# Exponent rows of two heads formed by TensorE for the first sample's layer 1 and the last sample's layer 3

## The chip, the cores and the metric

The kernel runs on one core of a Trainium2 chip. The metric is device time in microseconds (us). The kernel before took 2969.06 us as the median of three runs (2968.53 to 2969.58 us). Its trace comes from one further execution, recorded by the hardware profiler; all stretches and durations below are from that one.

## The reference

Four graph layers run one after the other on 32 samples of 512 nodes with 256 channels, each with a normalisation ahead and a residual behind. One adjacency matrix (512 x 512) serves all samples. Layers 1 and 3 are graph attention layers (GAT) with four heads of 64 channels; layer 0 is single-head and layer 2 multi-head attention over queries and keys. Layer 1 is shown, layer 3 differs in its parameters only.

```
h = relu(layernorm(x))
q = (h @ W).reshape(B, N, H, D)                 # B 32, N 512, H 4, D 64
e_src, e_dst = q . a_src, q . a_dst             # (B, N, H) each
e = e_src[:, :, None, :] + e_dst[:, None, :, :] # (B, N, N, H)
e = where(e >= 0, e, 0.2 * e)
e = where(adj > 0, e, NEG_INF)
attn = softmax(e, axis=2)
x = x + elu(einsum('bijh,bjhd->bihd', attn, q).reshape(B, N, H * D))
```

The kernel does not form `e` and its exponent element by element. The exponent of a leaky ReLU of a sum is the larger of two products, one factor of which belongs to the row node and one to the column node. So a weight is max(row value, column scale) times adjacency, and a second column factor goes into the values. The row values are `grow`: for each head one number for each of the 512 nodes, each number wanted in all 128 partitions.

## The kernel before

Samples go through the four layers as a software pipeline written out in full. In slot n the engines work on sample a = n (layer 0, then the preparation of layer 1), b = n - 1 (the aggregation of layer 1, then layer 2 up to its weights) and c = n - 2 (the rest of layer 2, then layer 3); three sets of buffers serve the three. Each engine has its own queue, whose order is the order of the calls in its `slot` function, and the engines meet through semaphores. The first slot (`first`) and the last ones have fewer samples in flight: slot 1 holds samples 1 and 0, slot 33 holds only sample 31 in layers 2 and 3.

A GAT layer g of one sample goes through these steps:
- ScalarE writes the exponents `grow` [128, head, tile] (L505, `gat_row_exp`) and the column scales `gval` (L512, L514).
- TensorE transposes `grow` into a bank of PSUM, 16 rows (head, tile) of 128 nodes (L1045, `gat_rows`). VectorE copies them to `growT` (L730, `gat_rows_out`).
- SP's queue writes `growT` to DRAM (L316), waits for that, and loads the rows back into all 128 partitions by two transfers of 512 KB: heads 0 and 1 into `qT`, heads 2 and 3 into `hT` (L320, `spread`).
- VectorE forms the weights of a head in four instructions (L743, `gat_weights`), one for each tile of 128 nodes: the row (in `qT` or `hT`) against `gval`, times the adjacency `adjT`, into `pA` (heads 0, 2) or `pB` (heads 1, 3). Ahead of head 0 it waits for both transfers (`r_loaded`, 32).
- POOL multiplies the values with their factor (L371, `gat_values`). TensorE aggregates (L1058, `gat_aggregate`, 32 pairs of half-width matmuls for each head). VectorE normalises (L755, L757). ELU and residual follow (L531, L523, L538, L383, L767).

Head 2 reuses the buffer of head 0, so its weights wait for the aggregation of head 0 (`gagg_ready`).

In the middle of the run the work of the other two samples stands between these steps on each queue. VectorE's queue at slot 1 holds, between the copy of the rows and head 0, only the statistics of sample 1 (L635, L644), and the shift of that norm (L652) after the first instruction of head 1. In slot 33 nothing stands between the copy of the rows and head 0.

Of the kernel before, what the change touches and what calls it, by code (L numbers as in the profile page):

```python
# [5 lines left out]
def gnn_stack_kernel(nc, x, adj, W1, W2, W3, gat1_W, gat1_a, Wq, bq, Wk, bk, Wv, bv, Wo, bo,  # L6
# [11 lines left out]
    P = 128  # L18
    HALF = P // 2
    B, N, C = x.shape  # L20
    NT = N // P
# [14 lines left out]
    with ctx:  # L36
        def sb(name, shape, dt=f32):
            return ctx.enter_context(nc.sbuf_tensor(name, shape, dt))


        ident = sb("ident", [P, P])
# [17 lines left out]
        def sets(name, shape):  # L59
            return [sb(f"{name}{s}", shape) for s in range(SETS)]  # L60
# [22 lines left out]
        grow = sets("grow", [P, H, NT])  # L83
# [9 lines left out]
        gat_p = [[pA[s], pB[s]] for s in range(SETS)]  # L93

        gat_r = [[qT[s][:, 0, :], qT[s][:, 1, :], hT[s][:, 0, :], hT[s][:, 1, :]] for s in range(SETS)]
# [12 lines left out]
        ps = ctx.enter_context(nc.psum_tensor("ps", [P, 8, 512], f32))  # L108

        def sem(name):  # L110
            return ctx.enter_context(nc.semaphore(name))
# [57 lines left out]
        def per_gat(name, per=1):  # L169
            return {g: Signal(f"{name}_{g}", per) for g in (1, 3)}  # L170
# [43 lines left out]
        rT_out = per_gat("rT_out")  # L214
        r_written = per_gat("r_written", 16)
        r_loaded = per_gat("r_loaded", 32)
        gP_ready = per_gat("gP_ready", H)
        gagg_ready = per_gat("gagg_ready", H)
        grinv = per_gat("grinv", H)
# [402 lines left out]
        def _(dve):  # L622
# [109 lines left out]
            def gat_weights(w, g, h, *ts):  # L732
                if w is None:
                    return
                s = w.s
                if ts[0] == 0:
                    if h == 0:
                        r_loaded[g].wait(dve, w, 32)
                        gval_ready[g].wait(dve, w, 1)
                    if h >= 2:  # L740
                        gagg_ready[g].wait(dve, w, h - 1)
                for t in ts:
                    last = nc.vector.scalar_tensor_tensor(  # L743
                        out=gat_p[s][h % 2][:, t, :], in0=gat_r[s][h],
                        scalar=gval[s][:, 1, t, h:h + 1], in1=adjT[:, t, :], op0=ALU.max, op1=ALU.mult)
                if ts[-1] == NT - 1:
                    last.then_inc(gP_ready[g].sem, 1)
# [193 lines left out]
        def _(pe):  # L941
# [99 lines left out]
            def gat_rows(w, g):  # L1041
                if w is None:
                    return
                grow_ready[g].wait(pe, w)
                nc.tensor.transpose(ps[0:H * NT, BANK[f"RT{g}"], 0:P], grow[w.s][:, :, :].rearrange("p h t -> p (h t)"),  # L1045
                                    ident[:, :]).then_inc(rT_ready[g].sem, 1)

            def gat_aggregate(w, g, h):
                if w is None:
                    return  # L1050
                s = w.s
                gvals_ready[g].wait(pe, w, h + 1)
                gP_ready[g].wait(pe, w, h + 1)
                for t in range(NT):
                    for j in range(NT):
                        for half in range(2):
                            lo, hi = half * HALF, (half + 1) * HALF
                            last = nc.tensor.matmul(  # L1058
                                ps[lo:hi, BANK[f"G{g}.{h}"], t * DV:(t + 1) * DV],
                                gat_p[s][h % 2][:, j, t * P + lo:t * P + hi],  # L1060
                                vals[s][:, j, h * DV:(h + 1) * DV],
                                start=(j == 0), stop=(j == NT - 1))
                last.then_inc(gagg_ready[g].sem, 1)
# [72 lines left out]
            def slot(a, b, c, d):  # L1136
# [14 lines left out]
                qx_ready[3].wait(pe, c, 1); aggregate0(a, 0); gat_max_across(c, 3); transposed(b, 2, 1)  # L1151
                weights_transposed0(a, 2); weights_transposed0(a, 3); gat_max_spread(c, 3)
                transposed(b, 2, 2); aggregate0(a, 1); transposed(b, 2, 3); gat_rows(c, 3); aggregate0(a, 2)
                pT0_dve.wait(pe, a, 2); qk_columns(b, "QT", 0); aggregate0(a, 3); qk_columns(b, "KT", 0)
                qk_columns(b, "QT", 1); qk_columns(b, "KT", 1)
# [17 lines left out]
                pT2_act[1].wait(pe, b, 1); weights_transposed2(b, 0, 3)  # L1173
                pT2_dve[0].wait(pe, b, 1); weights_transposed2(b, 2, 0)
                gexp_ready[1].wait(pe, a, 2); weights_transposed2(b, 2, 1); gat_rows(a, 1)
                gat_aggregate(c, 3, 2)
                pT2_act[0].wait(pe, b, 2); gat_aggregate(c, 3, 3)
# [84 lines left out]
```

## Time and profile before

| | |
|---|---|
| median of three runs | 2969.06 us (2968.53 to 2969.58) |
| the profiled execution | 2968.62 us |
| its span | 2966.8 us |
| TensorE matmuls busy | 2859.6 us (96%) |
| VectorE busy | 2128.6 us (72%) |
| ScalarE busy | 1681.5 us (57%) |
| POOL busy | 827.2 us (28%) |
| mean share of the DMA engines on queue q1 | 10.6% |
| loads of rows, `qT` and `hT` | 64 each, 512 KB; median 4.0 and 4.9 us from issue to landing |

The span is what lies between the first and the last instruction of the profiled execution; 1.8 us of its time lie around it. A busy share is a mean over the whole span: it tells nothing of a stretch in which the pipeline fills or drains. Matmuls are pipelined and their ends are modelled. PEclk is TensorE's granted clock as a share of 2.4 GHz.

### The profile page before, as it was taken

How to read it: one execution, taken by the hardware profiler on the slowest of the kernel's cores; microseconds unless marked ns; L12 is line 12 of the kernel's file. 1: busy time of each engine (PE TensorE's matmuls, PEld its weight loads, DVE VectorE, ACT ScalarE, POOL GpSimd, SP SyncE). 2: the span in 40 equal slices, each digit the busy share in tenths (PEclk: the TensorE clock that was granted, in tenths of full speed). 3: DMA queues.
4: the chain of work that ended last, by engine and by line, in shares of the span. 5: the costliest groups of instructions: out<-in, count | busy, mean ns of one | idle time of the engine just before them, and what ended most of it. 6: DMA issues, size and time to landing. Idle time of an engine off the chain costs nothing.

```text
span 2966.8 us, 67544 instructions
## 1 busy us (share of the span) xinstructions
PE 2859.6 (96%) x27366; PEld 2006.1 (68%) x27366; DVE 2128.6 (72%) x5596; ACT 1681.5 (57%) x3554; POOL 827.2 (28%) x917
## 2 busy tenths in 40 slices
PE   5899999999999999999999999999999999999974
PEld 3667776767767667767667767666767666767653
DVE  4567877777877776877777877777787776787663
ACT  2546656556656655656655656655655655665642
POOL 2132222233222233232233222323222323232221
PEclk8999999999999999999999999999999999999987
DMA  3011011111011101011101011101011101001100
GB/s 101 9 36 37 30 44 44 29 38 40 28 44 44 37 30 44 23 44 44 38 29 44 23 44 44 44 23 44 25 43 44 44 23 44 32 28 37 37 16 29
DMA packets 58838, 109.86 MB, mean 37 GB/s; under 512 B 5568, under 2 KB 41408, under 8 KB 58528
## 3 DMA queue, kind: packets, MB, share of 16 engines
q1 hardware_dynamic: 58032, 104.61, 10.6%
q8 instruction: 218, 3.57, 0.5%
q0 software_dynamic: 496, 0.92, 0.3%
q14 instruction: 92, 0.75, 0.1%
HBM read 88.21 MB, written 17.30 MB: 36 GB/s over the span
## 4 chain that ended last, share of the span: by engine, by line
PE 78%; DVE 12%; POOL 6%; issue 2%; ACT 1%; DMA 1%; POOLq 0%; DVEq 0%; SPq 0%; ACTq 0%
PE ps L957 19%; PE ps L1058 11%; PE ps L1084 8%; PE ps L963 8%; PE ps L1093 8%; PE ps L1120 8%; PE ps L1014 8%; PE ps L948 4%; POOL rstd L361 3%; DVE stats L635 3%; POOL xc L411 2%; DVE pB L743 2%; PE ps L1002 2%; DVE nb L652 1%; DVE hn L819 1%
## 5 line engine op out<-in xcount | busy, mean ns | idle before, releaser
L383 POOL TENSOR_TENSOR qx<-qx,xc 128x512 f32<-128x512 f32 x128 | 163.4, 1277 | 883.8 <-ACT qx L523 883.8
L635 DVE BATCH_NORM_STATS2 stats<-xc 128x6 f32<-128x256 f32 x384 | 134.6, 413 | 328.5 <-POOL xc L393 264.1
L1058 PEld LDWEIGHTS ps<-vals,pA 128*64 128x64 f32 x8192 | 258.9, 140 | 73.9 <-issue 73.9
L442 ACT ACTIVATE hn<-xc,nb,rstd 128x256 f32<-128x256 f32 x384 | 209.1, 592 | 164.8 <-DVE nb L652 161.8
L1058 PE MATMUL ps<-vals,pA 128*64 128x65 f32 x8192 | 271.3, 225 | 21.5 <-DVE pA L743 21.5
L957 PE MATMUL ps<-wgat,hT 128*128 128x264 f32 x1024 | 273.1, 401 | 4.6 <-ACT hT L451 4.6
L1058 PE MATMUL ps<-vals,pB 128*64 128x65 f32 x8192 | 265.3, 223 | 4.4 <-DVE pB L743 4.3
L1058 PEld LDWEIGHTS ps<-vals,pB 128*64 128x64 f32 x8192 | 251.0, 138 | 20.9 <-issue 20.9
L451 ACT COPY hT<-ps 128x1024 f32<-128x1024 f32 x128 | 129.7, 1013 | 227.8 <-PE ps L948 223.6
L1084 PE MATMUL ps<-qx,qT 64*128 64x512 f32 x1024 | 249.8, 615 | 1.1 <-DVE hn L757 0.9
L358 POOL TENSOR_SCALAR rstd<-mv 128x4 f32<-128x4 f32 x160 | 74.9, 468 | 611.0 <-DVE mv L644 611.0
L1014 PE MATMUL ps<-vals,pB 128*128 128x256 f32 x1024 | 243.1, 381 | 1.1 <-ACT vals L463 1.1
L948 PE MATMUL ps<-ident,hn 128*128 128x128 f32 x1024 | 202.0, 285 | 40.0 <-ACT hn L442 34.1
L1120 PE MATMUL ps<-pX,vals 128*64 128x512 f32 x512 | 233.6, 599 | 2.3 <-DVE pA L796 2.3
L963 PE MATMUL ps<-hT,wqkvo 128*128 128x512 f32 x512 | 231.5, 595 | 0.8 <-ACT hT L451 0.8
L993 PE MATMUL ps<-hT,qT 128*128 128x512 f32 x512 | 228.3, 599 | 1.1 <-ACT qT L457 1.1
L948 PEld LDWEIGHTS ps<-ident,hn 128*128 128x128 f32 x1024 | 134.1, 143 | 134.2 <-issue 53.4
L957 PEld LDWEIGHTS ps<-wgat,hT 128*128 128x128 f32 x1024 | 183.5, 194 | 55.5 <-issue 26.5
L1014 PEld LDWEIGHTS ps<-vals,pB 128*128 128x128 f32 x1024 | 190.6, 191 | 38.9 <-issue 14.8
L743 DVE SCALAR_TENSOR_TENSOR pA<-qT,gval,adjT 128x512 f32<-128x512 f32 x256 | 189.9, 784 | 18.2 <-DMA hT<-r_dram 18.0
L361 POOL TENSOR_TENSOR rstd<-rstd,minus_half 128x4 f32<-128x4 f32 x160 | 192.4, 1203 | 13.3
L743 DVE SCALAR_TENSOR_TENSOR pB<-qT,gval,adjT 128x512 f32<-128x512 f32 x256 | 185.0, 744 | 0.0
(141 smaller groups left out, 6103.5 us busy)
## 6 DMA issues: line engine op xcount, KB each, us to landing
qT<-r_dram SPq DMA_DIRECT2D x64, 512.0 KB, 4.0
hT<-r_dram SPq DMA_DIRECT2D x64, 512.0 KB, 4.9
x_in<-in_x SPq DMA_DIRECT2D x32, 512.0 KB, 3.9
out_x<-xc SPq DMA_DIRECT2D x32, 512.0 KB, 3.0
pX<-in_adj SPq DMA_DIRECT2D x1, 1024.0 KB, 8.0
r_dram<-growT SPq DMA_DIRECT2D x64, 8.0 KB, 1.3
pX<-in_L_gnn_W SPq DMA_DIRECT2D x2, 256.0 KB, 4.7
pA<-in_L_gnn_a POOLq DMA_DIRECT2D x8, 64.0 KB, 9.6
```

The costliest lines, as they stand in the source:

```text
L361: nc.gpsimd.tensor_tensor(rstd[s][:, :], rstd[s][:, :], minus_half[:, :], ALU.pow).then_inc(rstd_ready[norm].sem, 1)
L635: last = nc.vector.bn_stats(stats[s][:, t, :], src[:, t, :])
L743: last = nc.vector.scalar_tensor_tensor(out=gat_p[s][h % 2][:, t, :], in0=gat_r[s][h], scalar=gval[s][:, 1, t, h:h + 1], in1=adjT[:, t, :] ...
L948: last = nc.tensor.transpose(ps[:, bank + k, t * P:(t + 1) * P], hn[s][:, t, k * P:(k + 1) * P], ident[:, :])
L957: last = nc.tensor.matmul(at, src[w.s][:, k, t * P:(t + 1) * P], wt[:, k, 0:width], start=(k == 0), stop=(k == KT - 1))
L963: last = nc.tensor.matmul(ps[:, bank + m, :], wt[:, k, m * P:(m + 1) * P], hT[w.s][:, k, :], start=(k == 0), stop=(k == KT - 1))
L993: last = nc.tensor.matmul(ps[:, BANK[f"E{t}"], :], qT[s][:, k, t * P:(t + 1) * P], hT[s][:, k, :], start=(k == 0), stop=(k == KT - 1))
L1014: last = nc.tensor.matmul(rows_in(BANK["A"])[:, t, :], pB[s][:, t, j * P:(j + 1) * P], vals[s][:, j, 0:C], start=(j == 0), stop=(j == NT - 1))
L1058: last = nc.tensor.matmul(ps[lo:hi, BANK[f"G{g}.{h}"], t * DV:(t + 1) * DV], gat_p[s][h % 2][:, j, t * P + lo:t * P + hi], vals[s][:, j, h ...
L1084: last = nc.tensor.matmul(ps[:, BANK[f"S{p}.{t}"] + hh, :], qT[s][at, p, t * P:(t + 1) * P], kT[s][at, p, :], start=True, stop=True)
L1093: last = nc.tensor.transpose(ps[:, BANK[f"PT{h}.{t}"], j * P:(j + 1) * P], prob2[w.s][h][:, t, j * P:(j + 1) * P], ident[:, :])
L1120: last = nc.tensor.matmul(ps[hh * D:(hh + 1) * D, BANK[f"G2.{p}"], :], vals[s][:, j, h * D:(h + 1) * D], probT2[s][h][:, :, j * P:(j + 1) ...
```

## The change

For two (sample, layer) pairs, sample 0 in layer 1 and sample 31 in layer 3, the rows of heads 0 and 1 are also formed by TensorE: it transposes a column of `grow` that is broadcast over 128 columns, so that a tile of 128 nodes comes out alike in all partitions of a PSUM bank. Four transposes make a row; a semaphore `r_by_pe` counts the rows. VectorE reads `in0` of heads 0 and 1 from that bank, and waits for `r_by_pe` ahead of each of these heads, for the two transfers only ahead of head 2. The transfers are still made in full. In all other pairs nothing changes.

```diff
--- before.py
+++ after.py
@@ -214,6 +214,12 @@
         rT_out = per_gat("rT_out")
         r_written = per_gat("r_written", 16)
         r_loaded = per_gat("r_loaded", 32)
+
+        BY_PE = {(0, 1): (1, 3), (B - 1, 3): (1, 0)}
+        r_by_pe = sem("r_by_pe")
+
+        def lone(w, g):
+            return list(BY_PE).index((w.c, g)) if (w.c, g) in BY_PE else None
         gP_ready = per_gat("gP_ready", H)
         gagg_ready = per_gat("gagg_ready", H)
         grinv = per_gat("grinv", H)
@@ -734,14 +740,18 @@
                     return
                 s = w.s
                 if ts[0] == 0:
+                    if lone(w, g) is not None and h < 2:
+                        dve.wait_ge(r_by_pe, 2 * lone(w, g) + h + 1)
+                    elif h == (0 if lone(w, g) is None else 2):
+                        r_loaded[g].wait(dve, w, 32)
                     if h == 0:
-                        r_loaded[g].wait(dve, w, 32)
                         gval_ready[g].wait(dve, w, 1)
                     if h >= 2:
                         gagg_ready[g].wait(dve, w, h - 1)
+                row = ps[:, BY_PE[w.c, g][h], :] if lone(w, g) is not None and h < 2 else gat_r[s][h]
                 for t in ts:
                     last = nc.vector.scalar_tensor_tensor(
-                        out=gat_p[s][h % 2][:, t, :], in0=gat_r[s][h],
+                        out=gat_p[s][h % 2][:, t, :], in0=row,
                         scalar=gval[s][:, 1, t, h:h + 1], in1=adjT[:, t, :], op0=ALU.max, op1=ALU.mult)
                 if ts[-1] == NT - 1:
                     last.then_inc(gP_ready[g].sem, 1)
@@ -1044,6 +1054,13 @@
                 grow_ready[g].wait(pe, w)
                 nc.tensor.transpose(ps[0:H * NT, BANK[f"RT{g}"], 0:P], grow[w.s][:, :, :].rearrange("p h t -> p (h t)"),
                                     ident[:, :]).then_inc(rT_ready[g].sem, 1)
+                if lone(w, g) is None:
+                    return
+                for h in range(2):
+                    for t in range(NT):
+                        last = nc.tensor.transpose(ps[:, BY_PE[w.c, g][h], t * P:(t + 1) * P],
+                                                   grow[w.s][:, h, t:t + 1].broadcast_to([P, P]), ident[:, :])
+                    last.then_inc(r_by_pe, 1)
 
             def gat_aggregate(w, g, h):
                 if w is None:
```

TensorE's queue at the end of the prologue and the start of slot 1 (sample 0's layer 1 and sample 1's layer 0), before:

```order
L957 MATMUL ps<-wgat,hT 128x264 x8
L1032 MATMUL ps<-ident,dm 4x128
L1038 MATMUL ps<-ident,dmax 128x4
L1045 MATMUL ps<-ident,grow 16x128
L1058 MATMUL ps<-vals,pA 64x65 x32
L948 MATMUL ps<-ident,hn 128x128 x8
L1058 MATMUL ps<-vals,pB 64x65 x32
```

The same place in the changed kernel, whose lines are numbered 10 to 17 higher here:

```order
L967 MATMUL ps<-wgat,hT 128x264 x8
L1042 MATMUL ps<-ident,dm 4x128
L1048 MATMUL ps<-ident,dmax 128x4
L1055 MATMUL ps<-ident,grow 16x128
L1061 MATMUL ps<-ident,grow 128x128 x8
L1075 MATMUL ps<-vals,pA 64x65 x32
L958 MATMUL ps<-ident,hn 128x128 x8
L1075 MATMUL ps<-vals,pB 64x65 x32
```

Eight transposes are new, between the transpose that the DMA path needs and the first aggregation; the rest keeps its order.

VectorE's queue at the same place, with what each instruction waits for, before:

```order
L730 COPY growT<-ps 16x128 [waits rT_ready_1]
L635 BN_STATS stats<-x_in 128x6 [waits x_loaded1,setup_ok]
L635 BN_STATS stats<-x_in 128x6 x3
L644 BN_AGGR mv<-stats 128x2 [waits stats_ok_0]
L644 BN_AGGR mv<-stats 128x2 x3
L743 SCALAR_TENSOR_TENSOR pA<-qT,gval,adjT 128x512 [waits gval_ready_1,r_loaded_1]
L743 SCALAR_TENSOR_TENSOR pA<-qT,gval,adjT 128x512 x3
L743 SCALAR_TENSOR_TENSOR pB<-qT,gval,adjT 128x512
L652 SCALAR_TENSOR_TENSOR nb<-mv,rstd 128x4 [waits rstd_ready_0]
L743 SCALAR_TENSOR_TENSOR pB<-qT,gval,adjT 128x512 x3
```

And in the changed kernel, whose lines are 6 to 10 higher here:

```order
L736 COPY growT<-ps 16x128 [waits rT_ready_1]
L641 BN_STATS stats<-x_in 128x6 [waits x_loaded1,setup_ok]
L641 BN_STATS stats<-x_in 128x6 x3
L650 BN_AGGR mv<-stats 128x2 [waits stats_ok_0]
L650 BN_AGGR mv<-stats 128x2 x3
L753 SCALAR_TENSOR_TENSOR pA<-ps,gval,adjT 128x512 [waits gval_ready_1,r_by_pe]
L753 SCALAR_TENSOR_TENSOR pA<-ps,gval,adjT 128x512 x3
L753 SCALAR_TENSOR_TENSOR pB<-ps,gval,adjT 128x512 [waits r_by_pe]
L658 SCALAR_TENSOR_TENSOR nb<-mv,rstd 128x4 [waits rstd_ready_0]
L753 SCALAR_TENSOR_TENSOR pB<-ps,gval,adjT 128x512 x3
```

No instruction moves; the source of heads 0 and 1 is a bank of PSUM, and the wait for the transfers is gone from here.

VectorE's queue at the end (sample 31, layer 3), before:

```order
L730 COPY growT<-ps 16x128 [waits rT_ready_3]
L743 SCALAR_TENSOR_TENSOR pA<-qT,gval,adjT 128x512 [waits gval_ready_3,r_loaded_3]
L743 SCALAR_TENSOR_TENSOR pA<-qT,gval,adjT 128x512 x3
L743 SCALAR_TENSOR_TENSOR pB<-qT,gval,adjT 128x512 x2
L755 RECIPROCAL rinv<-ps 128x4 [waits gagg_ready_3]
L757 TENSOR_TENSOR hn<-ps,rinv 128x4x64 [waits grinv_3]
L743 SCALAR_TENSOR_TENSOR pB<-qT,gval,adjT 128x512 x2
L743 SCALAR_TENSOR_TENSOR pA<-hT,gval,adjT 128x512 [waits gagg_ready_3]
L743 SCALAR_TENSOR_TENSOR pA<-hT,gval,adjT 128x512 x3
```

And in the changed kernel:

```order
L736 COPY growT<-ps 16x128 [waits rT_ready_3]
L753 SCALAR_TENSOR_TENSOR pA<-ps,gval,adjT 128x512 [waits gval_ready_3,r_by_pe]
L753 SCALAR_TENSOR_TENSOR pA<-ps,gval,adjT 128x512 x3
L753 SCALAR_TENSOR_TENSOR pB<-ps,gval,adjT 128x512 [waits r_by_pe]
L753 SCALAR_TENSOR_TENSOR pB<-ps,gval,adjT 128x512
L765 RECIPROCAL rinv<-ps 128x4 [waits gagg_ready_3]
L767 TENSOR_TENSOR hn<-ps,rinv 128x4x64 [waits grinv_3]
L753 SCALAR_TENSOR_TENSOR pB<-ps,gval,adjT 128x512 x2
L753 SCALAR_TENSOR_TENSOR pA<-hT,gval,adjT 128x512 [waits gagg_ready_3,r_loaded_3]
L753 SCALAR_TENSOR_TENSOR pA<-hT,gval,adjT 128x512 x3
```

The wait for the transfers has moved from head 0 to head 2, past the eight multiplications of heads 0 and 1 and the norm of head 0.

## Rows read from the trace of the kernel before

**Rows 1.** The page: the chain that ended last, by engine.

```profile
PE 78%; DVE 12%; POOL 6%; issue 2%; ACT 1%; DMA 1%; POOLq 0%; DVEq 0%; SPq 0%; ACTq 0%
```

**Rows 2.** Waits of VectorE: total us, times, longest; whole span, then 2830 to 2865.

```profile
DVE pA L743 <- DMA hT<-r_dram: 18.0, 3, 6.7
...
DVE pA L743 <- DMA hT<-r_dram: 6.7, 1, 6.7
```

**Rows 3.** The chain in order of time: start, us, what; both places.

```profile
66.65 4.70 DMA hT<-r_dram
...
78.00 1.90 PE ps L948 x8
...
2936.92 4.86 DMA hT<-r_dram
...
2950.15 3.21 PE ps L1058 x64
```

**Rows 4.** Timeline, first place: start, us, engine, line, what, [idle before, releaser].

```profile
64.26 0.27 PE L1045 MATMUL ps<-ident,grow 128*16 128x128 f32 x1 [0.82 <-ACT grow L505]
...
66.30 0.38 DVE L644 BATCH_NORM_AGGREGATE mv<-stats 128x2 f32<-128x6 f32 x4
...
67.23 1.04 POOL L361 TENSOR_TENSOR rstd<-rstd,minus_half 128x4 f32<-128x4 f32 x1
71.38 2.74 DVE L743 SCALAR_TENSOR_TENSOR pA<-qT,gval,adjT 128x512 f32<-128x512 f32 x4 [4.70 <-DMA hT<-r_dram]
...
74.26 3.73 PE L1058 MATMUL ps<-vals,pA 128*64 128x65 f32 x64 [9.73 <-DVE pA L743]
...
78.04 2.74 DVE L743 SCALAR_TENSOR_TENSOR pA<-hT,gval,adjT 128x512 f32<-128x512 f32 x4 [1.20 <-PE ps L1058]
...
86.49 2.09 PE L1058 MATMUL ps<-vals,pA 128*64 128x65 f32 x64
...
100.30 0.66 PE L1002 MATMUL ps<-ident,pA 128*128 128x128 f32 x4 [0.20 <-ACT pA L473]
```

**Rows 5.** Timeline, second place, the last sample's layer 3.

```profile
2934.59 0.28 PE L1045 MATMUL ps<-ident,grow 128*16 128x128 f32 x1 [0.73 <-ACT grow L505]
...
2934.90 0.28 DVE L730 COPY growT<-ps 16x128 f32<-16x128 f32 x1 [0.63 <-PE ps L1045]
...
2935.52 1.77 POOL L371 TENSOR_TENSOR vals<-qx,gval 128x256 f32<-128x256 f32 x3
...
2941.80 2.74 DVE L743 SCALAR_TENSOR_TENSOR pA<-qT,gval,adjT 128x512 f32<-128x512 f32 x4 [6.62 <-DMA hT<-r_dram]
...
2944.69 3.32 PE L1058 MATMUL ps<-vals,pA 128*64 128x65 f32 x64 [9.82 <-DVE pA L743]
...
2949.93 2.73 DVE L743 SCALAR_TENSOR_TENSOR pA<-hT,gval,adjT 128x512 f32<-128x512 f32 x4
...
2953.95 3.73 DVE L743 SCALAR_TENSOR_TENSOR pB<-hT,gval,adjT 128x512 f32<-128x512 f32 x4
...
2955.30 1.84 POOL L383 TENSOR_TENSOR qx<-qx,xc 128x512 f32<-128x512 f32 x1 [18.00 <-ACT qx L523]
```

**Rows 6.** Lines L743 and L812, whole span: ns min/median/max, first and last start.

```profile
L743 DVE SCALAR_TENSOR_TENSOR pA<-qT,gval,adjT x256: 715/746/1121, 71.4 to 2943.8; 128x512 f32<-128x512 f32 x128
...
L812 DVE TENSOR_TENSOR qT<-ps,qx x64: 678/682/692, 159.3 to 2902.9; 128x512 f32<-128x512 f32 x64
```

**Rows 7.** Timeline, 95 to 97 us, POOL and VectorE.

```profile
95.06 1.26 POOL L383 TENSOR_TENSOR qx<-qx,xc 128x512 f32<-128x512 f32 x1 [4.39 <-ACT qx L523]
...
95.98 0.69 DVE L661 CUSTOM_DVE_ANT_0 pA<-ps,mask_pos 128x512 f32<-128x512 f32 x1 [0.92 <-PE ps L993]
```

**Rows 8.** Stretches of 1 us: width, busy shares (counts) by engine, PEclk, DMA, GB/s.

```profile
66.00:67.00 1.00, 0.00 (x0) 0.00 (x0) 0.54 (x5) 0.00 (x0) 1.00 (x3) 0.78 0.00 0
...
80.00:81.00 1.00, 1.00 (x34) 1.00 (x36) 0.97 (x4) 0.95 (x1) 0.00 (x0) 0.90 0.00 0
...
2937.00:2938.00 1.00, 0.00 (x0) 0.00 (x0) 0.00 (x0) 0.00 (x0) 0.30 (x1) 0.58 0.42 98
```

## The prediction

> **What bounds the kernel now.** I read the page's chain first, then the waits, then the chain and the timeline around the two places that the diff names. The chain that ended last is 78% TensorE, with DMA at 1% [rows 1]: in the long middle of the program a row loaded by DMA is hidden. The waits of VectorE say the same in another way: of the 64 loads of exponent rows (32 samples, two GAT layers) only three made VectorE idle, 18.0 us together [rows 2]. One of the three, 6.7 us near 2862 us, belongs to the layer 3 of the sample before the last; the diff leaves it alone. The other two are the diff's two places: 4.70 us at 71.4 us, first sample, layer 1 [rows 4], and 6.62 us at 2941.8 us, last sample, layer 3 [rows 5]. There the pipeline is filling or draining and no other sample has work for the engines: TensorE sits idle for 9.73 us and 9.82 us until VectorE has built the weights of head 0 [rows 4, 5]. Both loads stand in the chain themselves, 4.70 us and 4.86 us [rows 3], so these idle times are time of the whole program.
>
> **What goes, first place.** The first multiplication for head 0 (L743) no longer waits for the two loads but for four transposes on TensorE. What is late next? VectorE has its own queue ahead of it: the statistics of sample 1 (L635, L644), which run from the row copy to 66.68 us [rows 4]. The eight new transposes stand behind the one of `gat_rows`, which starts at 64.26 us and takes 0.27 us [rows 4]. Eight transposes at the low clock took 1.90 us in the chain here [rows 3], so all of them are done by 64.53 + 1.90 = 66.43 us, before VectorE is free. The full 4.70 us goes. TensorE does the added work in time in which it was idle, so it costs nothing; without that cover it would be 8 x 0.24 us.
>
> **What goes, second place.** Here VectorE has nothing else to do: its row copy ends at 2934.90 + 0.28 = 2935.18 us, and the wait of 6.62 us begins [rows 5]. The transpose of `gat_rows` ends at 2934.87 us [rows 5]; four transposes took 0.66 us in another stage [rows 4], so the first row stands in PSUM at about 2935.53 us, and some 0.05 us later VectorE begins. That is 0.4 us of the old wait kept, 6.2 us gone. At the low clock four take half of 1.90 us, and 5.9 us would go. The second row's four transposes run beside the multiplications of head 0.
>
> **The moved wait.** The wait for the loads now stands ahead of head 2. Queued behind it are the rest of heads 2 and 3 and their norms, and TensorE's last two aggregations wait for those. It costs nothing if the loads land first. Head 2 began at 78.04 us; 4.70 us earlier is 73.3 us, and the loads landed at 71.35 us [rows 3, 4]: 2.0 us to spare. At the second place it is 2949.93 - 6.2 = 2943.7 us against 2941.78 us: 1.9 us to spare [rows 3, 5]. The two DMA issues and the write before them stay as they were on SP's queue, as the copy that they wait for is not moved.
>
> Another wait might come up behind head 0: the shift of sample 1's norm (L652) stands after head 1's first multiplication, needs POOL's result, and POOL ends it at 67.23 + 1.04 = 68.27 us [rows 4]. VectorE gets there at 66.7 + 5 x 0.67 = 70.0 us. 1.7 us to spare.
>
> **Reading PSUM.** Sixteen multiplications take one input from PSUM now. No row shows this form. From SBUF alone it takes 746 ns; a product of one PSUM and one SBUF tensor of the same size takes 682 ns [rows 6]. I take the second, as it is the same pair of memories: 0.06 us less each, four on the path at each place, 0.5 us together. On the other side I keep the same step upwards, +0.5 us. The Trainium skill speaks against the saving: "VectorE: DVE Perf Modes", section "The TRN2 errata", gives a fixed part of 120 cycles for a PSUM source and 58 for SBUF at 0.96 GHz, some 65 ns more each, so that this term would be +0.5 us and the time an estimated 2958.7 us; the rows here go the other way, 682 ns against 746 ns.
>
> A collision with POOL matters too, as at the second place head 0 now runs beside POOL's making of the values (2935.52 to 2937.29 us). With two SBUF inputs, L743 does collide: four of them took 3.73 us where POOL's addition ran, and that addition took 1.84 us [rows 5], against 1.26 us elsewhere [rows 7]. But an operation with one PSUM and one SBUF input began at 95.98 us, inside POOL's addition of 95.06 us, and neither was longer for it (0.69 and 1.26 us) [rows 7]. I take no collision. If there is one, head 0 waits until 2937.29 us at worst: 1.8 us back.
>
> **The clock.** TensorE's granted clock fell from 2.4 to 1.2 GHz at about 66.5 us and 2937.2 us, after TensorE had had little to do, and rose at about 80.1 us, after work without a break from 74.26 us [rows 3, 4, 8]. So the first aggregation took 3.73 us, against 2.09 us after the rise [rows 4], and the first two at the end 3.32 and 3.21 us [rows 3, 5]. After the change TensorE's idle time is 3 to 4 us instead of 9.7, and the rise may fall on other work. The bounds: all of these at the high clock would save 1.64 + 0.6 (the eight transposes at twice 0.66 us instead of 1.90 us) + 1.23 + 1.12 = 4.6 us; falling the other way, the last two at 3.73 us and the next three of the first place at 3.73 instead of 2.09 us cost 0.41 + 0.52 + 4.92 = 5.8 us. I take 0, for the idle time is still followed by a start at whatever level the clock fell to.
>
> **The sum.** 4.70 + 6.2 + 0.5 = 11.4 us. The profiled execution took 2968.62 us (2966.8 us of span and 1.8 us around it), which gives 2957.2 us; the median of the runs is 0.44 us above that execution, so I predict 2957.7 us. The rest of the program should pass the first gain on: everything after the first place hangs on the chain of its own results, and no other transfer is waited for in it but the third wait of [rows 2], which is relative to a copy of its own.
>
> **Rivals.**
> 1. The clock stays up. The idle time is cut to a third, and the transposes are work within it. The Trainium skill, "TensorE: Matmul & The Clock Gate", section "What's actually happening", has the low clock as the default that recent activity lifts; the two falls in the trace agree. By the rows the time would be 2957.7 - 4.6 = 2953.1 us. Against it: aggregation 0 still starts after a stretch with little work.
> 2. A part of the gain stays out. Either the collision with POOL does happen (2959.5 us), or the first place's gain is used up in the fill by another wait, so that only the second counts: 2957.7 + 4.95 = 2962.6 us. For it: the first place lies ahead of 2890 us of program in which POOL, ACT and VectorE hand over to one another many times. Against it: 78% of the chain is TensorE.
> 3. No gain: the change moves the wait and does not remove it, for instance because head 2's loads are late after all or the rows from PSUM come late at both places. 2969.1 us. The margins of 2.0 and 1.9 us speak against it.
> 4. Slower. The earlier start leaves the clock at its low level through the fill, where TensorE works nearly without a break from 74 us on. The same aggregation costs 3.73 against 2.09 us, 1.64 us for each 2.09 us of work. The gain of 11.4 us is gone when 14.5 us more of such work runs low; 30 us of it would give 2957.7 + 23.5 = 2981 us. For it: the clock is low at just this place. Against it: it rose after less than 6 us of work.
>
> **How the numbers follow.** Forecast 0.70, with its own range of 2955.5 to 2959.5 us; rival 1 0.10; rival 2 0.13; rival 3 0.05; rival 4 0.02. The range takes in most of rivals 1 and 2 and the bounds of the clock: 2953.5 to 2962.2 us. Differences of 0.2%, 5.9 us, are about the least that a measurement of this kernel can tell from no change. Below 2963.1 us lie the forecast, rival 1 and nearly all of rival 2: 0.92 for faster; 0.06 for the same, rival 3 and an edge of rival 2; 0.02 for slower.
>
> **What would show it.** The waits of VectorE should keep one entry for the row loads, of about 6.7 us near 2850 us, and lose the two of 4.70 and 6.62 us. L743 should start at about 66.7 us, right behind L644, with no idle time; and at the end within 0.5 us of the row copy. The new transposes should show as eight matmuls of about 0.1 us spacing behind L1045's, and L743 from PSUM at 0.68 us. Head 2 should begin without a wait for a DMA. I am wrong if head 2 waits for r_dram, if L743 from PSUM is longer than 0.8 us, or if the chain shows the gain of the first place given back before 200 us.

## The result and the profile after

The changed kernel takes 2956.24 us (median of six runs, 2954.62 to 2957.13 us) against 2969.32 us (six runs, 2968.53 to 2971.29 us) for the kernel before: a ratio of 0.9955 with an interval of 0.9942 to 0.9968. Predicted were 2957.7 us. On another chip a second set gave 2956.96 us against 2969.26 us (e10). The profiled execution of the changed kernel took 2957.13 us, with a span of 2955.3 us; against 2968.62 us of the one before that is 11.49 us less, where the working on record gave 11.4. The medians lie 13.1 us apart, as the profiled execution of before was among its quicker ones and that of after the slowest of its six.

The first view to read is again the one of VectorE's waits. The column behind the colon holds us in total, times, and the longest. Of the three waits for exponent rows [rows 2] one is left, the one that the change leaves alone:

```profile
DVE pA L753 <- DMA hT<-r_dram: 6.9, 1, 6.9
```

(L743 of before is L753 of after, L644 is L650, L1045 is L1055, the aggregation is L1075 in after; L1061 are the new transposes.) The timeline of after at the first place shows start, duration, engine, line, operation, count and in brackets the idle time ahead and its releaser:

```profile
64.25 0.37 PE L1055 MATMUL ps<-ident,grow 128*16 128x128 f32 x1 [0.83 <-ACT grow L511]
64.42 1.91 PE L1061 MATMUL ps<-ident,grow 128*128 128x128 f32 x8
...
66.39 0.38 DVE L650 BATCH_NORM_AGGREGATE mv<-stats 128x2 f32<-128x6 f32 x4
66.69 2.69 DVE L753 SCALAR_TENSOR_TENSOR pA<-ps,gval,adjT 128x512 f32<-128x512 f32 x4
...
69.53 3.74 PE L1075 MATMUL ps<-vals,pA 128*64 128x65 f32 x64 [3.20 <-DVE pA L753]
...
73.20 1.65 PE L958 MATMUL ps<-ident,hn 128*128 128x128 f32 x8
73.37 2.08 DVE L753 SCALAR_TENSOR_TENSOR pA<-hT,gval,adjT 128x512 f32<-128x512 f32 x3 [1.28 <-PE ps L1075]
```

Head 0 starts without idle time right behind the statistics (no bracket at 66.69), where it had waited 4.70 us [rows 4]. Head 2 (73.37) waits for TensorE, not for its load. The last place, in the same view:

```profile
2928.88 1.04 PE L1061 MATMUL ps<-ident,grow 128*128 128x128 f32 x8
...
2929.09 0.28 DVE L736 COPY growT<-ps 16x128 f32<-16x128 f32 x1 [0.63 <-PE ps L1055]
...
2929.52 2.73 DVE L753 SCALAR_TENSOR_TENSOR pA<-ps,gval,adjT 128x512 f32<-128x512 f32 x4 [0.16 <-PE ps L1061]
...
2929.70 1.78 POOL L377 TENSOR_TENSOR vals<-qx,gval 128x256 f32<-128x256 f32 x3
...
2932.40 3.73 PE L1075 MATMUL ps<-vals,pA 128*64 128x65 f32 x64 [2.48 <-DVE pA L753]
...
2938.04 2.73 DVE L753 SCALAR_TENSOR_TENSOR pA<-hT,gval,adjT 128x512 f32<-128x512 f32 x4
2938.27 3.59 PE L1075 MATMUL ps<-vals,pB 128*64 128x65 f32 x64 [2.14 <-DVE pB L753]
```

Here 0.16 us of the 6.62 us [rows 5] remain, TensorE's idle time falls from 9.82 to 2.48 us, and head 2 starts without a wait. The last two aggregations of the low clock are longer than before (3.73 and 3.59 us against 3.32 and 3.20).

How far each point of the program has moved forward, by the starts in both traces:

| point | before | after | earlier by |
|---|---|---|---|
| head 0, first sample | 71.38 | 66.69 | 4.69 |
| its aggregation of head 0 | 74.26 | 69.53 | 4.73 |
| its aggregation of head 1 | 79.83 | 74.78 | 5.05 |
| scores of the next slot | 177.28 | 171.75 | 5.53 |
| last sample's projection in layer 3 | 2925.98 | 2920.16 | 5.82 |
| head 0, last sample | 2941.80 | 2929.52 | 12.28 |
| its aggregation of head 1 | 2950.15 | 2938.27 | 11.88 |
| the last output's store | 2963.42 | 2951.93 | 11.49 |

Read downwards this is the account: 4.69 us at the first place, 6.46 us at the last (12.28 - 5.82), 0.04 us from the shorter multiplications of head 0 at the first place (4.73 - 4.69), 1.09 us picked up between the two (5.82 - 4.73), and 0.79 us lost behind the last place (12.28 - 11.49), all of it in two longer aggregations. The sum is 11.49 us.

### The profile page after: what moved, and what is told of

Same layout as the page of the kernel before. It is cut to its first block, busy times and chain, and to the rows that moved or that the text cites. A ratio compares the mean times of both kernels' runs of the same rounds, so it can differ in the third digit from the quotient of the medians.

```text
span 2955.3 us, 67578 instructions
## 1 busy us (share of the span) xinstructions
PE 2861.2 (97%) x27382; PEld 2009.4 (68%) x27382; DVE 2128.1 (72%) x5596; ACT 1681.7 (57%) x3554; POOL 826.8 (28%) x917
## 4 chain that ended last, share of the span: by engine, by line
PE 78%; DVE 12%; POOL 6%; issue 2%; ACT 1%; DMA 0%; POOLq 0%; SPq 0%; DVEq 0%; ACTq 0%
PE ps L967 19%; PE ps L1075 11%; PE ps L1101 8%; PE ps L1110 8%; PE ps L973 8%; PE ps L1137 8%; PE ps L1024 8%; PE ps L958 4%; DVE stats L641 3%; POOL rstd L367 3%; POOL xc L417 3%; DVE pB L753 2%; PE ps L1012 2%; DVE nb L658 1%; DVE hn L829 1%
## 5 line engine op out<-in xcount | busy, mean ns | idle before, releaser
L1075 PEld LDWEIGHTS ps<-vals,pA 128*64 128x64 f32 x8192 | 257.1, 140 | 60.3 <-issue 60.3
L1075 PE MATMUL ps<-vals,pA 128*64 128x65 f32 x8192 | 269.6, 225 | 7.7 <-DVE pA L753 7.7
L1075 PE MATMUL ps<-vals,pB 128*64 128x65 f32 x8192 | 265.6, 224 | 6.1 <-DVE pB L753 6.1
L1075 PEld LDWEIGHTS ps<-vals,pB 128*64 128x64 f32 x8192 | 251.3, 139 | 22.6 <-issue 22.6
L753 DVE SCALAR_TENSOR_TENSOR pA<-qT,gval,adjT 128x512 f32<-128x512 f32 x248 | 184.5, 786 | 7.0 <-DMA hT<-r_dram 6.9
L562 ACT ACTIVATE pX<-pX,negmax 128x512 f32<-128x512 f32 x256 | 183.3, 720 | 0.6 <-DVE negmax L797 0.6
```

What stands on the lines that cost most here:

```text
L753: last = nc.vector.scalar_tensor_tensor(out=gat_p[s][h % 2][:, t, :], in0=row, scalar=gval[s][:, 1, t, h:h + 1], in1=adjT[:, t, :], op0=AL ...
L1075: last = nc.tensor.matmul(ps[lo:hi, BANK[f"G{g}.{h}"], t * DV:(t + 1) * DV], gat_p[s][h % 2][:, j, t * P + lo:t * P + hi], vals[s][:, j, h ...
```

## Experiments

The theory: each place gives back the wait that VectorE loses there, the two add up, and nothing in between takes them back. The rivals: the first gain is eaten in the fill; the moved wait or the added TensorE work costs part of it; the PSUM source brings or costs something of its own; TensorE's clock makes or breaks the difference. All ratios are to the kernel before on the same chip.

**e1: the first place only**

```
-        BY_PE = {(0, 1): (1, 3), (B - 1, 3): (1, 0)}
+        BY_PE = {(0, 1): (1, 3)}
```

> The changed kernel with only the first place (sample 0, layer 1). Theory: each place gives its own wait back and the long middle passes the first gain on unchanged. At the first place L743's wait of 4.70 us goes, and the trace of the changed kernel is 5.2 us ahead at 85 us and 5.8 us ahead at 2920 us, so this kernel is 5 to 6 us faster than before, about 2963.7 us, and the last place shows its old wait of 6.6 us. Rival: the first gain is used up in the fill or in the middle and all of the 13 us comes from the last place and the clock; then this kernel is within 2 us of before, 2967 to 2970 us.

Measured: 2962.39 us against 2970.05 us, ratio 0.9974 (0.9964 to 0.9984), 7.7 us less. The waits of VectorE and the last place of e1:

```profile
DVE pA L753 <- DMA hT<-r_dram: 13.2, 2, 6.8
```

```profile
2936.12 2.74 DVE L753 SCALAR_TENSOR_TENSOR pA<-qT,gval,adjT 128x512 f32<-128x512 f32 x4 [6.80 <-DMA hT<-r_dram]
...
2939.01 3.74 PE L1075 MATMUL ps<-vals,pA 128*64 128x65 f32 x64 [10.00 <-DVE pA L753]
```

The gain of the first place reaches the end of the program, some 2890 us later; the rival that loses it in the fill is out. It came out larger than the theory's 5 to 6 us; e2 shows how far such a difference can be trusted. The last place is here as before, with its old wait, and yet its first two aggregations take 3.74 and 3.66 us, not 3.32 and 3.20. So the 0.79 us lost there in the changed kernel cannot be put down to the shorter wait.

**e2: the last place only**

```
-        BY_PE = {(0, 1): (1, 3), (B - 1, 3): (1, 0)}
+        BY_PE = {(B - 1, 3): (1, 0)}
```

> The changed kernel with only the last place (sample 31, layer 3). Theory: 6.46 us of wait go there, less what the clock takes back on the two aggregations behind it (0.8 us in the trace of the changed kernel), so 5.7 to 6.5 us faster than before, about 2963 us; the first place shows its old 4.70 us. Together with the kernel that has the first place alone the gains add up to that of the whole change, 13 us in the medians, within 2 us. Rival: the gains do not add, because one place's gain depends on the other through the point in time at which the clock falls; then the sum of the two differs from 13 us by more than 3 us.

Measured: 2963.68 us, ratio 0.9978 (0.9969 to 0.9986), 6.4 us less. The timeline of e2 at the two places:

```profile
71.86 2.74 DVE L753 SCALAR_TENSOR_TENSOR pA<-qT,gval,adjT 128x512 f32<-128x512 f32 x4 [5.07 <-DMA hT<-r_dram]
```

```profile
2935.23 1.91 PE L1061 MATMUL ps<-ident,grow 128*128 128x128 f32 x8
...
2936.33 2.73 DVE L753 SCALAR_TENSOR_TENSOR pA<-ps,gval,adjT 128x512 f32<-128x512 f32 x4 [0.57 <-PE ps L1061]
```

The transposes met the low clock here and head 0 waited 0.57 us for them, between the 0.4 us on record and the 5.9 us branch (0.72 kept); in the changed kernel they met the high clock, 1.04 us for eight, and 0.16 us was kept. The two halves alone add to 14.0 us, the whole change to 13.1 us: additive within their intervals.

How much of one or two us is noise shows in e2 itself. Up to its last place it is the program of before, and both start the masked distances of the first sample at 62.19 us, but the next slot's scores start at 177.28 us in the trace of before and at 175.33 us in e2's:

```profile
175.33 7.13 PE L1003 MATMUL ps<-hT,qT 128*128 128x512 f32 x16
```

Two executions of one stretch of code differ by 2 us, so a shift of 1 us between two places of two traces (the 1.09 us above) carries no cause by itself. Part of the difference is TensorE's clock: the eight normalised transposes behind the first aggregation took 1.97 us before and 1.09 us in e2.

**e3: the added transposes in all 64 layers**

```
+                if lone(w, g) is None:
+                    for n in range(2 * NT):
+                        nc.tensor.transpose(ps[:, BANK[f"RT{g}"], (n % NT) * P:(n % NT + 1) * P],
+                                            grow[w.s][:, n // NT, n % NT:n % NT + 1].broadcast_to([P, P]), ident[:, :])
```

> The changed kernel, and in the 62 other (sample, layer) pairs eight transposes of the same kind ahead of the transpose of the rows, into the same bank of PSUM, where nothing reads them: the cost of the added work where other samples fill TensorE. Theory: in the middle TensorE is the bound, so each pair pays about 8 x 0.11 us at full clock, 62 x 0.88 = 55 us in all, 3011 us. Rival: the transposes fit into gaps that TensorE has there anyway (it waits for the exponents just then); then the time is within 10 us of the changed kernel, under 2967 us.

The added ones write what nobody reads; they are the TensorE work of the change without its effect, ahead of the transpose of the rows instead of behind it. Measured: 3011.12 us (two runs), ratio 1.0138 (1.0119 to 1.0156), 54.9 us more than the changed kernel, or 0.89 us for each of 62 sets of eight. The instructions of their line (ns: least, median, most; first and last start):

```profile
L1057 PE MATMUL ps<-ident,grow x496: 272/273/421, 141.0 to 2903.9; 128*128 128x128 f32 x166
```

In the middle, where TensorE is the bound, the same eight transposes cost nearly their whole time; at the two places of the change they cost next to nothing: of the sixteen only the first four of the last place stand in the chain that ended last, with 0.45 us. So this way of spreading rows pays only where TensorE is idle, and there the row load was the bound.

**e5 and e6: the loads of heads 2 and 3 made late**

Ahead of the two row loads SP writes `growT` to another place in DRAM, once (e5) or three times (e6, shown), and waits for it each time:

```
+                if lone(w, g) is not None:
+                    for n in range(3):
+                        sp.dma_start(late_dram, growT[s][:, :]).then_inc(r_late, 16)
+                        sp.wait_ge(r_late, 32 + 16 * (3 * lone(w, g) + n + 1))
```

> The changed kernel with one more write of the rows to DRAM, and the wait for it, ahead of the write and the two loads, at the two places only: the loads of heads 2 and 3 land about 1.4 us later. Theory: the moved wait has 1.9 us to spare at the first place and 2.1 us at the last, so nothing changes: 2956 us, within 1 us of the changed kernel. Rival: the loads were only just in time, or hold up something else; then 1.4 us more for each place, 2959 us.

> The same with three more writes and waits, so that the loads land about 4.1 us later. Theory: now the wait ahead of head 2 ends last at both places, by 4.1 - 1.9 = 2.2 us and 4.1 - 2.1 = 2.0 us, and head 2 is named as waiting for the DMA in the trace. At the first place head 2 feeds only the third aggregation, which comes some 4 us after it, so little of the 2.2 us may reach the end; at the last place the norm of head 1 and the fourth aggregation stand behind it and about 2 us do. In all 2 to 4.2 us more than the changed kernel, 2958 to 2960.5 us. Rival: the loads are not waited for at all even now; then 2956 us.

Measured: e5 2956.4 us (0.9955, 0.9942 to 0.9967), e6 2957.46 us (0.996, 0.9946 to 0.9973). One late write changes nothing, as the margins of 2.0 and 1.9 us on record want it: head 2 still waits for TensorE only. With three, VectorE's waits and its timeline in e6 show the loads late at both places:

```profile
DVE pA L759 <- DMA hT<-r_dram: 13.3, 3, 6.5
```

```profile
76.42 2.74 DVE L759 SCALAR_TENSOR_TENSOR pA<-hT,gval,adjT 128x512 f32<-128x512 f32 x4 [5.03 <-DMA hT<-r_dram]
...
2937.98 2.74 DVE L759 SCALAR_TENSOR_TENSOR pA<-hT,gval,adjT 128x512 f32<-128x512 f32 x4 [1.75 <-DMA hT<-r_dram]
```

The moved wait is real and has the margin that was read from the rows. Its price was smaller than expected, 1.1 us over e5 with intervals that overlap. The rows of the two traces put it at 0.6 us for each place. At the first, TensorE has other work from 75.53 us on and takes up head 2 without idle time at 80.03 us; from the second aggregation to the scores of the same slot e6 takes 11.00 us (73.52 to 84.52) and e5 10.39 us (74.50 to 84.89). At the last, from the second aggregation to the store of the output, it is 14.28 us (2936.38 to 2950.66) against 13.65 us (2937.80 to 2951.45).

**e7: the rows copied to SBUF before VectorE reads them**

```
+                for h in range(2):
+                    act.wait_ge(r_by_pe, 2 * lone(w, g) + h + 1)
+                    nc.scalar.copy(row_sb[:, h, :], ps[:, BY_PE[w.c, g][h], :]).then_inc(r_in_sb, 1)
...
-                row = ps[:, BY_PE[w.c, g][h], :] if lone(w, g) is not None and h < 2 else gat_r[s][h]
+                row = row_sb[:, h, :] if lone(w, g) is not None and h < 2 else gat_r[s][h]
```

> The changed kernel, but ScalarE copies the two rows from PSUM to SBUF at both places and VectorE reads them there, so that its multiplication has two inputs in SBUF again. It tests what reading PSUM is worth. Theory: the duration of a multiplication is the same from either memory (the trace of the changed kernel has 741 and 747 ns), but with two inputs in SBUF it collides with POOL, which makes the values at that time; the copy costs 0.65 us at the last place (hidden at the first behind the statistics), and the collision another 0.5 to 1.5 us there, with single multiplications of 1.1 us and more and POOL's rows over 0.65 us; 1 to 3 us slower than the changed kernel, 2957.5 to 2959.5 us. Rival: there is no collision, since POOL reads other tensors, and only the copy's 0.65 us is seen: all multiplications between 0.71 and 0.76 us, 2956.9 us.

Measured: 2955.74 us, ratio 0.9954 (0.9942 to 0.9967): no difference from the changed kernel in time, where 1 to 3 us more were expected. The timeline of the last place of e7 shows what was expected all the same:

```profile
2928.05 2.69 POOL L379 TENSOR_TENSOR vals<-qx,gval 128x256 f32<-128x256 f32 x3
2928.49 3.47 DVE L762 SCALAR_TENSOR_TENSOR pA<-pX,gval,adjT 128x512 f32<-128x512 f32 x4 [0.78 <-ACT pX L530]
...
2932.10 3.73 PE L1084 MATMUL ps<-vals,pA 128*64 128x65 f32 x64 [3.83 <-DVE pA L762]
```

With two SBUF inputs the four multiplications take 3.47 us beside POOL's three, which take 2.69; from PSUM it was 2.73 beside 1.78, neither longer for the other. From the row copy to the first aggregation there are 4.67 us in e7 and 3.31 in the changed kernel, 1.36 us more. The Trainium skill has this as a rule ("SBUF — State Buffer", section "Who interferes with whom": the two engines share a pair of ports; outside VectorE's two-port modes an instruction of it with at most one SBUF input keeps out of POOL's way, and one with two SBUF inputs contends with a POOL instruction that reads SBUF); the rows of e7 and of the changed kernel agree. The time did not show it, because the second aggregation (2.09 us in e7, 3.59 in the changed kernel) happened to find the high clock. With the clock moving by more than the effect, the run could not tell the two theories apart; that needed a kernel that holds the clock.

**e4: TensorE kept busy ahead of the two first aggregations**

```
+            def keep_busy(w, g, n):
+                if w is None or lone(w, g) is None:
+                    return
+                for _ in range(n):
+                    nc.tensor.transpose(ps[:, 0 if g == 1 else 5, 0:P], ident[:, :], ident[:, :])
...
+                gat_max_spread(a, 1); gexp_ready[1].wait(pe, a, 2); pe.wait_ge(setup_ok, 5); keep_busy(a, 1, 4); gat_rows(a, 1)
+                keep_busy(a, 1, 24)
```

Besides these, 6 and 2 at the earlier steps of the row preparation, and the same at the last place with 18 behind the rows. Their results are read by nobody.

> The changed kernel with idle transposes of the identity into an unused bank at both places, in stretches in which TensorE waits: 6, 2 and 4 between the steps of the row preparation, then 24 at the first place and 18 at the last ahead of the first aggregation. It tests what the clock costs there. Theory: the low clock comes from the little work before, so with TensorE kept at work the first aggregations of both places run at 2.4 GHz: 2.1 us instead of 3.7, the transposes behind it 1.1 instead of 1.65, and at the last place two aggregations at 2.1 us instead of 3.73 and 3.59; 3.5 to 5 us faster than the changed kernel, about 2952 us. Rival: the clock falls all the same, or the idle transposes run at the low clock, twice as long as reckoned (0.24 us each), and stand in front of the aggregation that is then ready; then the time is that of the changed kernel or up to 5 us more, 2956 to 2961 us.

Measured: 2951.55 us against 2970.05 us, ratio 0.9936 (0.9923 to 0.9948): 4.7 us less than the changed kernel's 2956.24 us on another chip. The granted clock stands in the seventh column behind the window (PEclk) of the view by windows; first the changed kernel, then e4, between the row transposes and the aggregations:

```profile
66.00:67.00 1.00, 0.33 (x2) 0.00 (x0) 0.85 (x6) 0.00 (x0) 0.97 (x3) 0.50 0.00 0
...
2937.00:2938.00 1.00, 0.00 (x0) 0.00 (x0) 1.00 (x2) 0.00 (x0) 0.00 (x0) 0.50 0.00 0
```

```profile
66.00:67.00 1.00, 1.00 (x12) 1.00 (x11) 1.00 (x6) 0.00 (x0) 0.92 (x4) 1.00 0.18 29
...
2931.00:2932.00 1.00, 1.00 (x41) 1.00 (x38) 0.95 (x2) 0.00 (x0) 0.00 (x0) 1.00 0.85 221
```

And the timeline of e4 at both places:

```profile
64.89 2.78 PE L1069 MATMUL ps<-ident 128*128 128x128 f32 x24
...
69.09 2.09 PE L1081 MATMUL ps<-vals,pA 128*64 128x65 f32 x64 [1.42 <-DVE pA L753]
71.11 1.23 PE L958 MATMUL ps<-ident,hn 128*128 128x128 f32 x8
...
2930.78 2.09 PE L1081 MATMUL ps<-vals,pA 128*64 128x65 f32 x64 [0.51 <-DVE pA L753]
```

A level of 0.50 is 1.2 GHz, 1.00 is 2.4 GHz. The first aggregations take 2.09 us instead of 3.74 and 3.73, the second of the last place 2.09 instead of 3.59, and the normalised transposes 1.23 instead of 1.65: 1.65 + 1.64 + 1.50 + 0.42 = 5.2 us by the rows, near the 4.7 measured. The first rival of the prediction put such a gain at 4.6 us. The change alone does not bring it. Of the 5.2 us, 3.7 us (1.65 + 1.64 + 0.42) are there in the traces of e8 and e9 too, which have the same filler. The 1.50 us of the second aggregation at the last place are not: it takes 3.55 us in e8 and 3.29 us in e9, and 2.09 us in e7 without any filler. What decides its clock is not shown. "TensorE: Matmul & The Clock Gate" of the Trainium skill, section "What's actually happening", has the low clock as the default that activity lifts; these rows agree.

**e8: e4 with the rows in SBUF**

The edits of e7 on top of e4, meant to hold the clock in both.

> The kernel with the idle transposes, and the rows copied to SBUF by ScalarE before VectorE reads them: the test of reading PSUM again, with the clock held up at both places so that it cannot cover the difference. Theory: the two multiplications behind each other are no shorter from PSUM, but from SBUF they collide with POOL (in the trace with the clock left alone head 0 took 3.47 us instead of 2.73, POOL's three products 2.69 us instead of 1.78) and wait for the copy (0.6 us); 1.4 us at the last place and 0.2 us at the first, so 1.6 us slower than with the idle transposes alone: about 2953 us beside 2951.5 us. Rival: the collision is off the path, since the aggregation behind it is bound elsewhere; then 2951.5 us.

Measured: 2955.43 us against 2969.26 us, ratio 0.9953 (0.9941 to 0.9966), where e4 had 0.9936 on another chip. That is 3.9 us more than e4, where 1.6 us were expected. The last place of e8 in its timeline:

```profile
2927.39 2.69 POOL L379 TENSOR_TENSOR vals<-qx,gval 128x256 f32<-128x256 f32 x3
2927.83 3.47 DVE L762 SCALAR_TENSOR_TENSOR pA<-pX,gval,adjT 128x512 f32<-128x512 f32 x4 [0.78 <-ACT pX L530]
...
2931.44 2.09 PE L1090 MATMUL ps<-vals,pA 128*64 128x65 f32 x64 [1.87 <-DVE pA L762]
...
2935.68 3.55 PE L1090 MATMUL ps<-vals,pB 128*64 128x65 f32 x64 [2.15 <-DVE pB L762]
```

The copy and the collision cost what e7 showed, here in front of TensorE: idle 1.87 us against 0.51 us in e4, 1.36 us more. Of these 0.74 us are the longer multiplications (3.47 us against 2.73), the rest is the copy ahead of them. The clock was not held behind that: the second aggregation takes 3.55 us against 2.09, another 1.46 us. The longer idle time does not explain this, as the second aggregation takes 3.29 us in e9 behind the same 0.51 us as in e4, and 2.09 us in e7 behind 3.83 us. Together that is 2.8 us of the 3.9 us between the medians. The remaining 1.1 us stay open, and the chip does not account for them: measured against the kernel before on the same chip, e8 lies 4.7 us behind e4 (13.8 us gained against 18.5). So the times alone do not tell what the source is worth. By the rows of e7 and e8 reading from PSUM saves the 1.4 us of copy and collision at the last place, of which the collision is 0.74 us.

**e9: filler ahead of the first slots and of the last sample's layer 3 too**

```
+                bias_row(); poison(); awake(20); agg0_norm.wait(pe, a, 4); pe.wait_ge(setup_ok, 6); transposed(a, 1, 0)
+                transposed(a, 1, 1); transposed(a, 1, 2); transposed(a, 1, 3); awake(6); pe.wait_ge(setup_ok, 5)
...
+                masked0.wait(pe, a, 3); awake_last(c, 18, True); transposed(c, 3, 0); v_rows(a, 0, 1); transposed(c, 3, 1)
+                transposed(c, 3, 2); v_rows(a, 0, 2); transposed(c, 3, 3); awake_last(c, 4); v_rows(a, 0, 3)
```

`awake` is `keep_busy` into bank 7, on top of e4.

> The kernel with the idle transposes, and more of them in two other stretches in which TensorE waits: 20 and 6 in the prologue around the transposes of sample 0's layer 1 (TensorE idle there for 5.9 us and 1.2 us), 18 and 4 around those of the last sample's layer 3 (15.7 us and 1.1 us; they wait for the last residual, so that they come late in that stretch). Theory: the clock is up earlier, the 16 products for the heads (L967) take 4.2 us instead of 5.6 us in the prologue and 6.0 us at the end, and the eight transposes of the prologue 1.1 instead of 1.9 us; 3 to 4.5 us faster than with the idle transposes at the two places alone, about 2947.5 us. Rival: the added work is too short or too early, the clock stays low there, and the time is 2951 to 2953 us.

Measured: 2947.72 us, ratio 0.9928 (0.9916 to 0.9941), 9.2 us less than the changed kernel on the same chip: the quickest kernel of the study. Its timeline at the last sample:

```profile
2906.39 4.08 PE L1073 MATMUL ps<-ident 128*128 128x128 f32 x18 [11.02 <-POOL xc L417]
2910.96 1.91 PE L958 MATMUL ps<-ident,hn 128*128 128x128 f32 x8 [0.49 <-ACT hn L448]
...
2913.97 3.83 PE L967 MATMUL ps<-wgat,hT 128*128 128x264 f32 x16 [0.67 <-ACT hT L457]
...
2928.22 3.29 PE L1092 MATMUL ps<-vals,pB 128*64 128x65 f32 x64 [2.14 <-DVE pB L753]
2928.70 2.74 DVE L753 SCALAR_TENSOR_TENSOR pA<-hT,gval,adjT 128x512 f32<-128x512 f32 x4 [0.63 <-DMA hT<-r_dram]
```

The projection takes 3.83 us, against 6.03 us in e4. The transposes ahead of it still ran low, at 1.91 us: 18 fillers ran ahead of them behind 11.02 us of idle time, and the granted clock rose only between 2911 and 2912 us (0.65 in that stretch, 1.00 behind it). In the prologue the projection takes 3.80 us, against 5.58 us in e4, but the transposes ahead of it 1.94 us where 1.1 us were expected: the clock fell in the 3.54 us of idle time before them. For both sets of transposes the filler brought next to nothing (2.07 and 1.94 us in e4).

The last row shows something else: head 2 waits for its load here, 0.63 us, and at the first place 0.64 us. The first aggregation is 1.6 us shorter at the high clock, which takes most of the 2 us that the moved wait had to spare (in e4, with that aggregation as short, head 2 did not wait yet), and the write ahead of the loads took 2.39 and 2.54 us until the first load was issued, against 1.38 and 1.35 us in the changed kernel. Why the write took longer is not shown.

**e10: the changed kernel again, on the chip of e8 and e9**

> The changed kernel once more, on the same chip as the kernels with idle transposes, so that these can be compared on one chip. Theory: 2956.2 us as before, within 1 us, and the kernel with the idle transposes is 4 to 5 us faster because of them. Rival: a part of the difference was the chip; then this run is nearer to 2953 us.

Measured: 2956.96 us, ratio 0.9958 (0.9944 to 0.9972). The result holds on a second chip.

## Why the prediction was right, and where it was not

- **First place, 4.70 us.** Measured 4.69. VectorE's statistics are next late, as the rows said; the eight transposes met the low clock (1.91 us, 1.90 expected) and ended at 66.33 us, ahead of the 66.69 us at which VectorE came free.
- **Second place, 6.2 us.** Measured 6.46. The 0.4 us kept was too much: the chain has four of the transposes at 0.45 us instead of 0.66, and they start beside the end of the row's transpose, not behind it. 0.16 us was kept.
- **PSUM source, 0.5 us.** This term of the sum missed. It rested on another operation (682 ns, [rows 6]). The instructions of L753 from SBUF and from PSUM in the trace of after (ns: least, median, most):

```profile
L753 DVE SCALAR_TENSOR_TENSOR pA<-qT,gval,adjT x248: 718/747/1120, 151.1 to 2866.7; 128x512 f32<-128x512 f32 x124
...
L753 DVE SCALAR_TENSOR_TENSOR pA<-ps,gval,adjT x8: 717/741/751, 66.7 to 2931.5; 128x512 f32<-128x512 f32 x8
L753 DVE SCALAR_TENSOR_TENSOR pB<-ps,gval,adjT x8: 739/742/744, 69.3 to 2937.4; 128x512 f32<-128x512 f32 x8
```

  741 and 742 ns against 747: 6 ns each, and four behind each other take 2.69 and 2.73 us against 2.74, 0.06 us in all. Neither the saving of 64 ns nor the price of some 65 ns more is there. That price was worked out from "VectorE: DVE Perf Modes", section "The TRN2 errata", of the Trainium skill; these rows do not agree with it. The prices at both ends of the bound were wrong by about the same amount; a value in the middle, 0, would have been nearest.
- **The moved wait, nothing.** Right: no wait of VectorE for those loads in after, none with one late write in e5, and both with three in e6. The margin is that of the low clock, though: in e9, with the clock lifted, head 2 waits 0.64 and 0.63 us.
- **The shift of sample 1's norm.** Right in that it cost nothing.
- **No collision with POOL.** Right: 1.78 us and 2.73 us side by side. e7 shows what two SBUF inputs would have done.
- **The added transposes, nothing.** Right at the two places; e3 puts the price without their cover at 0.89 us a set.
- **The clock, 0.** Nearly right as a sum, but not because nothing moved. Two aggregations at the end became 0.79 us longer, the transposes of the first place 0.32 us shorter (1.97 to 1.65 us). That nothing came of it is a balance of two traces, not a rule; e4 is 4.7 us faster with the clock held, so the stake was as large as the bounds said.
- **The rivals.** Rival 1 did not come: the first aggregations took 3.74 and 3.73 us, at the low clock. The gain of the first place is not lost in the fill (e1). Rival 3 is out, as both waits are gone. Rival 4, a fill that runs low for long, did not come: the aggregation of head 1 took 2.09 us, 2.24 us before.

By terms: 4.70 + 6.2 + 0.5 was expected, 4.69 + 6.46 + 0.06 and some 0.3 us of clock and scatter was found. The sum is as near as it is since the 0.26 us too little at the second place and that 0.3 us stand against the 0.44 us too much from PSUM, which is luck. The medians moved by 13.1 us; the 1.6 us beyond the traces belong to none of the terms.

## What to carry to other kernels

Where a pipeline fills or drains, ask which wait ends last there and what VectorE or TensorE has in its own queue next: the wait's whole length is the gain only if nothing else is late within it. An exchange through DRAM of 6 us can there be replaced by eight transposes of a column that is broadcast, which are free on an idle TensorE and cost 0.89 us where it is the bound. Once the idle times are short, filler on TensorE may be worth a good part of what the change itself is (4.7 us at two places, 9.2 us with two more, beside 13.1 us), but whether it lifts the clock in time has to be read from the trace: in e9 eight transposes ran at the low clock behind 18 fillers, and in e8 and e9 the second aggregation of the last place did so with the same filler as in e4. A wait that the change moves must be read again too, since its margin shrinks as the work ahead of it gets faster.

## What was not expected of the hardware

- A multiplication with one PSUM and one SBUF input takes 741 ns, 747 ns with two SBUF inputs: the source hardly matters. That it keeps out of POOL's way matters more: 2.73 us beside POOL instead of 3.47 us for four.
- Two executions of the same stretch of code differed by 2 us (175.33 and 177.28 us) 115 us later. A single pair of traces therefore does not give causes to differences of 1 us in this program.
- Three late writes made head 2 of the first sample wait 5.03 us instead of 1.28 us, and the scores of that slot came only 0.6 us later against the second aggregation (11.00 us against 10.39), because TensorE had other work meanwhile.
- The same filler left the second aggregation of the last place at 2.09 us in one trace (e4) and at 3.29 us in another (e9), behind the same 0.51 and 2.14 us of idle time.
